# First half of the scores moved behind the weighted sum, half the transposes moved into the batch's own step, cross products reordered and PSUM banks dealt anew

### What is the reference?

```python
def attn(x):                       # 16 heads of 64; softmax over the 128 keys of a batch
    scores = einsum('bqhk,bshk->bhqs', Q, K) / 8
    return einsum('bqhk,hdk->bqd', einsum('bhqs,bshk->bqhk', softmax(scores), V), W_O) + b_O
def xattn(x, ctx):                 # every position mixes its own 16 heads: scores are 16 x 16
    scores = einsum('bshd,bsgd->bshg', q, k) / 8
    out = einsum('bshg,bsgd->bshd', softmax(scores), v)
    return transpose(out, (0, 2, 1, 3)).reshape(b, -1, 1024) @ Wo.T + bo
x = layernorm(x + attn(x))
x = layernorm(x + xattn(x, ctx_1024))
x = layernorm(x + ffn(x))          # the routing picks all 128 of 128 rows: light + heavy MLP
```

### What does the change do?

TensorE's order in a step becomes: transposes 2 and 3 of batch s-1, V, weighted sum, scores of heads 0 to 7, output projection, transposes of `p2`, scores of heads 8 to 15, V2, transpose of `x1`, transpose of `xn`, both halves of the cross weighted sum, both halves of the cross query projection, transposes 0 and 1 of batch s itself, cross output, cross scores. The other engines follow: VectorE takes the maxima of the first half ahead of the first residual sum, the inverse of the first eight row sums ahead of the third maximum, and evicts V2 between the later maxima; ScalarE runs two groups of exponentials ahead of the copy of `x1t` and copies transposes 0 and 1 at the end of the step; GpSimd divides the cross softmax ahead of the residual's bias. The transposes of `x1` and `xn`, the cross weighted sum, the cross queries and the cross output get other PSUM banks, so their waits change. The K2 units E of the first group all move into step 0.

```diff
-        V2, O, PT2, X1T, PV2, Q2, O2, S2 = [2, 3], 4, 5, 2, [3, 4], [5, 2], 3, 4
+        V2, O, PT2, PV2, Q2, O2, S2 = [2, 3], 4, 5, [4, 5], [2, 3], 2, 4
+        X1T, X2T, X2T_IN_LAST_STEP = 7, 0, 6
...
@@ SyncE: moves of v2 @@
                     if d:
                         sp.wait_ge(mm_pv2, 2 * s - 2)
-                    else:
-                        sp.wait_ge(v2s_ready, 2 * s)
+                    sp.wait_ge(v2s_ready, 2 * s)
...
@@ ScalarE @@
                 if bc:
-                    transposed(0)
-                    transposed(1)
+                    transposed(2)
+                    transposed(3)
...
                 if a:
                     exponentials(0)
+                    exponentials(1)
...
                 if bc:
                     act.wait_ge(mm_x1t, s)
                     nc.scalar.activation(x1t[:], bank(X1T, T), ACT.Copy).then_inc(x1t_ready, 1)
+                if not static or s > 2:
+                    x2_transposed(s - 1, X2T if a else X2T_IN_LAST_STEP)
                 if a:
-                    exponentials(1)
+                    exponentials(2)
...
                 if a:
-                    exponentials(2)
                     exponentials(3)
+                    transposed(0)
+                    transposed(1)
...
@@ VectorE @@
+                def inverse_sums(half):
+                    heads = slice(8 * half, 8 * half + 8)
+                    dve.wait_ge(exp_ready, 4 * s + 2 * half + 2)
+                    nc.vector.reciprocal(row_inv[:, heads], row_sum[:, heads]).then_inc(inv_ready, 1)
...
+                        if u == 0 and d and not projecting:
+                            sums2(s)
+                if a:
+                    score_max(0)
+                    score_max(1)
+                if bc:
                     dve.wait_ge(mm_o, s)
...
                     block_diagonal(s, 0)
-                if a:
-                    score_max(0)
+                    block_diagonal(s, 1)
                 if bc:
                     dve.wait_ge(rs1_ready, s)
                     nc.vector.tensor_scalar(x1[:], t1[:], mv1[:, 0:1], rs1[:, 0:1], ALU.subtract, ALU.mult).then_inc(x1_ready, 1)
                 if a:
-                    score_max(1)
-                if d:
-                    block_diagonal(s, 1)
+                    inverse_sums(0)
+                    score_max(2)
+                if bc:
+                    values2_out(0)
                 if a:
-                    score_max(2)
                     score_max(3)
+                if bc:
+                    values2_out(1)
...
@@ TensorE: one step, new order @@
+                if bc:
+                    transpose_p(s - 1, 2)
+                    transpose_p(s - 1, 3)
...
+                if a:
+                    pe.wait_ge(v_ready, 2 * s + 2)
+                    scores(0)
+                if bc:
+                    ring_wait(2)
+                    pe.wait_ge(ot_ready, 2 * s)
+                    for c in range(NC):
+                        last = nc.tensor.matmul(bank(O, D), ot[:, c * T:(c + 1) * T], wo[:, c * D:(c + 1) * D],
+                                                start=c == 0, stop=c == NC - 1)
+                    last.then_inc(mm_o, 1)
+                if d:
+                    ring_wait(3)
+                    transpose_p2(s)
+                if a:
+                    scores(1)
...
                         nc.tensor.matmul(bank(V2[u]), cg_hi[:, own], wv2_lo[:, cols], start=False, stop=True).then_inc(mm_v2, 1)
...
+                    if a:
+                        pe.wait_ge(exp_ready, 4 * s + 1)
+                    pe.wait_ge(x1_ready, s)
+                    nc.tensor.transpose(bank(X1T, T), x1[:], perm[:]).then_inc(mm_x1t, 1)
                     if late:
                         if a:
+                            pe.wait_ge(exp_ready, 4 * s + 2)
+                        transpose_x2(s - 1, X2T if a else X2T_IN_LAST_STEP)
...
                     weighted_v2(s, 0)
+                    weighted_v2(s, 1)
+                if bc:
+                    pe.wait_ge(x1t_ready, s)
+                    project_q2(0)          # waits for v2s_ready, 2 * s - 1
...
+                    project_q2(1)          # waits for v2s_ready, 2 * s
...
+                if a:
+                    if late:
+                        pe.wait_ge(xnt_ready, s - 2)
+                    transpose_p(s, 0)
+                    transpose_p(s, 1)
```

More of the change, by code:

```diff
@@ L166, in build @@
         S_BANK = [7, 0, 1, 6]
-        V2, O, PT2, X1T, PV2, Q2, O2, S2 = [2, 3], 4, 5, 2, [3, 4], [5, 2], 3, 4
-        BLOCK_BANKS = {"A": [3, 5, 4, 2], "B": [2, 3, 4, 5], "C": [2, 3, 4, 5], "D": [2, 3, 4, 5],
-                       "E": [2, 3, 4, 5], "F": [2, 3, 4, 5]}
+        V2, O, PT2, PV2, Q2, O2, S2 = [2, 3], 4, 5, [4, 5], [2, 3], 2, 4
+        X1T, X2T, X2T_IN_LAST_STEP = 7, 0, 6
+        BLOCK_BANKS = {blk: [2, 3, 4, 5] for blk in "ABCDEF"}
         FIRST_BANKS = S_BANK
@@ L371, in step @@
                 par, b_par = phase % 2, 1 - phase % 2
+                if d:
+                    over_sum2(s)
                 if a:
@@ L375, in step @@
                     nc.gpsimd.tensor_tensor(xres[par][:], xres[par][:], bo_row[:], ALU.add).then_inc(xres_ready, 1)
-                if d:
-                    over_sum2(s)
                 if bc:
@@ L491, in transposed @@
                 def transposed(u):
-                    act.wait_ge(mm_t, 4 * s - 4 + u + 1)
+                    act.wait_ge(mm_t, 4 * s + u + 1 if u < 2 else 4 * s - 4 + u + 1)
                     nc.scalar.activation(pt[:, u * BANK:(u + 1) * BANK], bank(T_BANK[u]), ACT.Copy).then_inc(pt_ready, 1)
@@ L515, in step @@
                     f_high(0)
+                projecting = phase < 2 and a
                 if bc:
-                    transposed(0)
-                    transposed(1)
+                    transposed(2)
+                    transposed(3)
                 if phase == 0 and a and bc:
@@ L524, in step @@
                     k2_out(g, "E")
+                if d and projecting:
+                    exp2(s)
                 if phase == 0 and a:
@@ L529, in step @@
                     split_hi(5)
[L530 to L534, removed]
                 if phase == 0 and a:
@@ L546, in step @@
                     split_hi(7)
+                if d and not projecting:
+                    exp2(s)
                 if not static or s > 2:
                     normed_x2(s - 1)
-                    x2_transposed(s - 1, V_BANK[0])
                 if a:
                     exponentials(0)
-                if phase == 0 and bc and a:
-                    act.wait_ge(mm_v2, 2 * s)
-                    c_high(g)
+                    exponentials(1)
                 if static and s == LAST - 1:
@@ L562, in step @@
                     nc.scalar.activation(x1t[:], bank(X1T, T), ACT.Copy).then_inc(x1t_ready, 1)
+                if not static or s > 2:
+                    x2_transposed(s - 1, X2T if a else X2T_IN_LAST_STEP)
                 if a:
-                    exponentials(1)
+                    exponentials(2)
+                if phase == 0 and bc and a:
+                    act.wait_ge(mm_v2, 2 * s)
+                    c_high(g)
                 if phase == 3 and not static:
@@ L713, in score_max, with values2_out @@
                                          AX.X, negate=True).then_inc(max_ready, 1)
+                def inverse_sums(half):
+                    heads = slice(8 * half, 8 * half + 8)
+                    dve.wait_ge(exp_ready, 4 * s + 2 * half + 2)
+                    nc.vector.reciprocal(row_inv[:, heads], row_sum[:, heads]).then_inc(inv_ready, 1)
+                def values2_out(u):
+                    if u == 0 and static and s == 1:
+                        dve.wait_ge(in_bv2, 16)
+                    if u == 0 and d:
+                        dve.wait_ge(v2_moved, 16 * 16 * (s - 1))
+                    dve.wait_ge(mm_v2, 2 * s - 2 + u + 1)
+                    nc.vector.tensor_tensor(v2s[:, u * BANK:(u + 1) * BANK], bank(V2[u]),
+                                            bv2_row[:, u * BANK:(u + 1) * BANK], ALU.add).then_inc(v2s_ready, 1)
                 if static and s == 0:
@@ L791, in step @@
                     regrouped(s)
-                if a:
-                    dve.wait_ge(exp_ready, 4 * s + 2)
-                    nc.vector.reciprocal(row_inv[:, 0:8], row_sum[:, 0:8]).then_inc(inv_ready, 1)
                 if bc:
@@ L801, in step @@
                 if a:
-                    dve.wait_ge(exp_ready, 4 * s + 4)
-                    nc.vector.reciprocal(row_inv[:, 8:16], row_sum[:, 8:16]).then_inc(inv_ready, 1)
+                    inverse_sums(1)
                 if d:
@@ L929, in weighted_v2 @@
             def weighted_v2(s, ih):
-                pe.wait_ge(pb_ready, 2 * (s - 2) + ih + 1)
+                pe.wait_ge(pb_ready, 2 * (s - 2) + 2)
                 for n in range(2 * J):
@@ L1003, in ring_wait @@
                         read_k2(r, "F")
```

(99 more changed lines are left out.)

### Where does the old version spend its time?

One profiled execution on the slowest core, in us unless ns is written; L12 is line 12 of the kernel. 1 busy time (PEld: TensorE's weight loads), 2 busy tenths in 40 slices (PEclk: granted clock), 3 DMA queues, 4 the chain that ended last, 5 costly groups with the idle time before them and its releaser, 6 DMA issues.

```text
span 449.7 us, 14957 instructions
## 1 busy us (share of the span) xinstructions
PE 405.2 (90%) x6068; PEld 350.8 (78%) x6068; DVE 292.0 (65%) x655; ACT 243.2 (54%) x828; POOL 146.4 (33%) x218
## 2 busy tenths in 40 slices
PE   8879799999899999998999989998999999898793
PEld 7668678788788788787888777887977878787672
DVE  3643786774857677776847777757757766837344
ACT  4674637455663654744656374665547366455331
POOL 5030516150341624431413442411515262503022
PEclk9989999999999999999999999999999999999998
DMA  8900201210110202110101112100101020111002
GB/s 240 328 2 1 52 10 44 65 46 2 25 32 8 50 18 85 32 25 7 41 9 28 35 32 72 44 6 14 45 7 38 19 48 15 37 25 25 25 4 68
DMA packets 43594, 19.20 MB, mean 43 GB/s; under 512 B 36544, under 2 KB 40896, under 8 KB 43536
## 3 DMA queue, kind: packets, MB, share of 16 engines
q1 hardware_dynamic: 42688, 16.88, 13.8%
q0 software_dynamic: 560, 1.38, 1.0%
q10 hardware_dynamic: 288, 0.07, 0.1%
HBM read 8.88 MB, written 1.05 MB: 22 GB/s over the span
## 4 chain that ended last, share of the span: by engine, by line
PE 61%; ACT 13%; DVE 11%; POOL 4%; issue 4%; SPq 3%; DMA 2%; POOLq 0%; DVEq 0%; ACTq 0%
ACT p L500 9%; PE ps L919 7%; PE ps L1070 6%; PE ps L1095 6%; PE ps L1017 5%; PE ps L1136 4%; PE ps L899 4%; POOL p L390 4%; PE ps L971 4%; PE ps L900 4%; PE ps L901 4%; PE ps L947 3%; PE ps L938 3%; DVE neg_max L712 3%; SPq L316 2%
## 5 line engine op out<-in xcount | busy, mean ns | idle before, releaser
L500 ACT ACTIVATE p<-ps,neg_max 128x128 f32<-128x128 f32 x256 | 89.9, 384 | 59.5 <-DVE neg_max L712 59.5
L390 POOL TENSOR_TENSOR p<-p,row_inv 128x1024 f32<-128x1024 f32 x32 | 60.7, 1896 | 87.3 <-DVE row_inv L794 75.2
L500 ACT ACTIVATION_READ_ACCUMULATOR p<-ps,neg_max 128x1 f32 x256 | 57.9, 226 | 0.0
L493 ACT ACTIVATE pt<-ps 128x512 f32<-128x512 f32 x64 | 35.0, 602 | 38.6 <-PE ps L1017 38.6
L1136 PE MATMUL ps<-x1t,wq 128*64 128x64 f32 x1024 | 36.6, 224 | 9.6 <-ACT x1t L562 9.6
L1017 PE MATMUL ps<-ident,p 128*128 128x128 f32 x256 | 34.6, 278 | 9.5 <-POOL p L390 9.5
L1136 PEld LDWEIGHTS ps<-x1t,wq 128*64 128x64 f32 x1024 | 32.8, 138 | 13.0 <-DVE pt L664 10.2
L712 DVE TENSOR_REDUCE neg_max<-ps 128x4 f32<-128x512 f32 x64 | 42.0, 680 | 0.2 <-PE ps L1121 0.2
L1017 PEld LDWEIGHTS ps<-ident,p 128*128 128x128 f32 x256 | 27.8, 140 | 14.6 <-POOL p L390 8.9
L743 DVE TENSOR_TENSOR ot<-ps,bv 128x512 f32<-128x512 f32 x32 | 22.0, 689 | 24.5 <-PE ps L1070 24.4
L380 POOL TENSOR_TENSOR ve<-mv,eps 128x1 f32<-128x1 f32 x16 | 3.0, 189 | 105.0 <-DVE mv L764 105.0
(11 more groups left out here) (138 smaller groups left out, 855.3 us busy)
## 6 DMA issues: line engine op xcount, KB each, us to landing
v<-v2s SPq DMA_DIRECT2D x256, 32.0 KB
xg<-x_t SPq DMA_DIRECT2D x4, 256.0 KB, 2.7
pt<-w_qk SPq DMA_DIRECT2D x4, 256.0 KB, 6.8
cg<-ctx_t SPq DMA_DIRECT2D x4, 256.0 KB, 3.1
wo<-w_o SPq DMA_DIRECT2D x2, 512.0 KB, 9.1
out<-x2b SPq DMA_DIRECT2D x4, 256.0 KB, 2.2
xres<-x_nat SPq DMA_DIRECT2D x15, 64.0 KB, 1.7
bv_row<-b_v POOLq DMA_DIRECT2D x1, 512.0 KB, 8.9
```

Source lines behind the costliest of these rows:

```text
L390: nc.gpsimd.tensor_tensor(ph, ph, row_inv[:, 8 * half:8 * half + 8].unsqueeze(2).to_broadcast([T, 8, T]), ALU.mult).then_inc(p_ready, 1)
L493: nc.scalar.activation(pt[:, u * BANK:(u + 1) * BANK], bank(T_BANK[u]), ACT.Copy).then_inc(pt_ready, 1)
L500: last = nc.scalar.activation(p[:, hd * T:(hd + 1) * T], bank(S_BANK[q])[:, pos * T:(pos + 1) * T], ACT.Exp, bias=neg_max[:, hd:hd + 1], a ...
```

### How long did it take before?

| what | value |
|---|---|
| time, median of 3 runs | 452.08 us (451.97 to 454.42) |
| profiled execution: its time, its span | 451.51 us, 449.7 us |
| granted TensorE clock, mean | 0.992 |
| busy PE (TensorE matmul) | 405.2 us, 90% |
| busy DVE (VectorE) | 292.0 us, 65% |
| busy ACT (ScalarE) | 243.2 us, 54% |
| busy POOL (GpSimd) | 146.4 us, 33% |
| TensorE, scores L1121, all 16 | 32.9 us |
| TensorE, output projection L1095, all 16 | 31.2 us |
| chain that ended last, by engine | PE 61%, ACT 13%, DVE 11%, POOL 4%, issue 4%, SP queue 3% |

### Did it help?

The kernel now needs 3.5% less time.

The changed kernel takes 437.18 us (median of 4 runs, 436.59 to 438.17); the ratio to the kernel before, whose four runs beside it have a median of 453.25 us, is 0.9646, 95% interval 0.9604 to 0.9689. The profiled execution took 438.17 us with a span of 436.3 us, the longest of the four; its first weights landed late.

The account below looks back on a forecast made before the run. TensorE was taken to bound the steady part, with at most 22.2 us of idle time there. 27.5 us of waits, less about 2 that stay, less about 9 new, gave some 16 us saved: 436 us, range 428 to 448.

Parts of the forecast that it names:

- 27.5 us of TensorE waits: TensorE's four waits before the change, for x1 (5.8), x1t's copy (9.6), normalised p (9.5) and at the cross output (2.6).
- 2 that stay: About 2 us of the four old waits remain; the cross output keeps some of its 2.6 us.
- 9 of new ones: New TensorE waits set against the gain, 8 to 10 us over 16 steps, taken as about 9.
- Main cause: Transpose of x1, 5.8 us late: half the scores and V2 ahead of it should bring nearly all back.
- Copy of x1t: Query projection's 9.6 us wait: the whole cross weighted sum ahead of it should bring nearly all back.
- Normalised p: Transposes of p, 9.5 us: mostly goes through earlier first maxima, transposes 0 and 1 moved, cross output and scores as cover.
- New waits: Per step, 0.3 to 0.4 us at the output projection; 0.2 for V2's eviction and the second p half.
- The slower outcome: Output projection, query projection and transpose 2 each wait about 0.8 us every step: 462 us; slower by over 0.5%: 0.09.

### Why was the prediction right, and where its reasons were not?

The forecast was 436 us (428 to 448) and the time is 437.18 us. Its sum was 27.5 us of TensorE waits, less 2 that stay, less 9 of new ones: 16 us. Step by step:

- **Main cause.** The prediction said that the transpose of x1 would find x1 ready, since V2 and half the scores now stand between the output projection and it. This held. The exchange of V2 and half the scores is the main cause of the outcome: TensorE's waits for x1 and for its transposed copy fell from 15.4 to 1.4 us, 5.5 of it at x1 and 8.5 at the copy (see the next point). The path from residual sum to x1 is as long as before (2.34 us from 229.14 to 231.48, and 2.34 from 236.52 to 238.86 before); between the output projection and the transpose TensorE has 2.90 us of other work now, against 2.37 with all scores and no V2 there before. With V2 alone put back ahead of the scores the kernel took 455.21 us, ratio 1.001 to the kernel before, and TensorE waited 20.4 us for x1. That is 14.6 us more than before, as half the scores are gone from the place too, while the wait for the copy stayed at 1.1 us. So V2's place does not bring the 8.5 us; it keeps the scores' leaving from costing more than that at x1, and the two moves pay only together. V2 could leave its old place because half the scores took over what it covered there, VectorE's eviction of the weighted sum. With the scores unsplit the output projection waited 21.2 us for that eviction, against 5.9, and the kernel took 473.92 us at the least; 21.0 us of waits for PSUM banks are in that time too, so it does not say what the split alone is worth.

- **Copy of x1t: the size held, the reason was not needed.** The 9.6 us of the query projection's wait were to come back because the whole cross weighted sum stands ahead of it. The wait did fall to 1.1 us. But with the cross products alternating as before, so that only half the sum stood there, it was 1.5 us, and the kernel took 440.93 us; with V2 put back it was 1.1. What the two traces show in place of this step is ScalarE's order: before, the copy stood behind a group of exponentials and began 1.02 us after the transpose (240.02 against 239.00); now two groups are done, ScalarE is idle, and it begins 0.31 us after. No run changed this order alone, so it is read from the traces and not shown by an experiment. The Trainium skill, page "Trainium Architecture — The Big Picture", section "Inside one NeuronCore", says that each engine has its own instruction stream and that streams meet only through semaphores; the trace agrees, with the copy, whose input was written by 239.30, at 240.02 us behind an exponential read out at 239.93. Joining the sums saved 2.2 us in 13 steps by another way, probably fewer switches between kinds of product, which the prediction left out.

- **Normalised p: the term was too large, and the transposes' part in it wrong.** Of 9.5 us "most" was to go; 4.8 stayed, 2.6 of it in one wait. And with transposes 0 and 1 back at the next step's start that wait was 4.0 us, no longer. What their new place brings is filling: with these two put back alone, TensorE waited 10.0 us for the regrouped cross sum, and the kernel took 446.99 us. What shortened the wait for p was not isolated; it stayed between 4.0 and 4.8 us in every run, also with the first maxima, which the prediction named, put back behind the residual sum (4.0 us).

- **New waits: right in sum, in part by luck.** Some 9 us were forecast, 8.4 came: 5.9 at the output projection, 1.6 for a bank that the next group's projection needs, 0.9 for V2's eviction. The forecast had the first as 0.3 to 0.4 us in every step; it came in nine of 16 steps, 3.0 us in eight of them and 2.9 in the last step alone, which it had not singled out. The 1.6 us it did not have. The reason that it gave for the first, the cross sums between the two evictions, held: with these moved behind both, the wait fell from 5.9 to 2.3 us, all in the last step, and the kernel took 434.37 us.

- **The balance.** 6.2 us of old waits stayed where 2 were forecast, so by the wait lists alone the gain is 27.5 - 6.2 - 8.4 = 12.9 us, not 16. The 2.2 us saved in 13 steps by joining the cross products stood on no line of the forecast and made up for part of it. That the forecast came within 1.2 us is therefore partly luck. The median fell by 14.9 us from the 452.08 of before, by 16.1 from the 453.25 of the runs beside it; the two profiled spans differ by 13.4, with 19.1 gained in the 13 middle steps and 5.7 lost outside them: the first weights' transfer took 3.1 us longer, and the last step, which no batch enters, has no scores to cover its eviction, waits 2.9 us and then runs at a lower clock.

The slower outcome, 462 us from three new waits of 0.8 us in every step, did not come: the streams of VectorE and ScalarE kept pace, and no new wait came in every step; the output projection waited in nine steps of 16, the query projection and the transposes of p five times in all.

### What carries over to other kernels?

On a saturated engine, list each wait's path through the other engines and put independent work of at least that length beside it; work that leaves a place must be replaced by other work if it covered something there, so such moves come in pairs. Check each pair by undoing one member: here, in 13 steps of the loop, V2's place was worth 16.0 us and the place of two of the transposes 10.1, and undoing both cost 27.7. The copy that the busiest engine waits for should find its own engine idle, and a stretch that the pipeline runs only once, at its end, loses the cover that the loop has.

### What was not expected of the hardware?

Behind a long wait the clock was lower. After the last step's 2.9 us wait the output projection took 3.17 us, against 2.0 in the loop, with the granted clock at 0.59 of full. The rows are two stretches of the kernel after: their length, the busy time of PE, PEld, DVE, ACT and POOL, each with its instructions, then the granted clock, the DMA share and GB/s.

```profile
366.00:372.60 6.60, 3.53 (x78) 2.98 (x68) 5.97 (x16) 1.90 (x4) 3.27 (x6) 1.00 0.22 52
372.60:376.80 4.20, 4.12 (x20) 4.05 (x21) 0.77 (x4) 0.00 (x0) 0.09 (x1) 0.59 0.00 0
```

0.59 is a stretch mostly at the lower of the two levels, 1.2 and not 2.4 GHz, behind 6.6 us in which TensorE was busy for 3.53. In the kernel before, whose last step had no such wait, those products took 1.95 us. The same came behind two others: with the cross sums moved behind both evictions the last step waited 2.34 us, the products took 2.74 us, and the clock was 0.60 from 371.50 to 375.00 us; and ahead of the loop the kernel before waited 3.19 us for p, and the clock behind it was 0.62 (28.79 to 33.30 us). The Trainium skill, page "TensorE: Matmul & The Clock Gate", section "What's actually happening", gives 1.2 GHz as the level after idling; the row agrees with the level.

Switches between kinds of product also cost time that no wait shows: from the transpose of x1 to the transposes of p the joined order took 3.42 us (231.84 to 235.26) and the alternating one 3.83 (232.74 to 236.57), the same products with two more switches, about 0.2 us each. Half of that came back: the transposes of p and the cross output behind them took 3.00 us in the joined order (235.26 to 238.26) and 2.81 in the alternating one (236.57 to 239.38), so the step grew by 0.23 us, from 17.95 to 18.18. Why it came back is open.
